# GpSimd waiting for the end of its own elementwise operations in a convolution-attention-MoE kernel

### What is the reference?

```python
xn = (x - run_mean[:, None, None]) * (inv * gamma)[:, None, None] + beta[:, None, None]
qkv = jnp.einsum('oc,bchw->bohw', qkv_w, xn) + qkv_b[:, None, None]
qkv = qkv.reshape(B, n, 3 * hd, H, W)          # B 16, n 4 heads, hd 32, H = W = 32
q, k, v = (qkv[:, :, :hd], qkv[:, :, hd:2 * hd], qkv[:, :, 2 * hd:])
attn = jnp.einsum('bnchw,bncyx->bnhwyx', q, k) / jnp.sqrt(jnp.float32(C))
attn = jax.nn.softmax(attn.reshape(B, n, H, W, H * W), axis=-1)
attn = attn.reshape(B, n, H, W, H, W)
av = jnp.einsum('bnhwyx,bncyx->bnchw', attn, v).reshape(B, C, H, W)
out = jnp.einsum('oc,bchw->bohw', out_w, av) + out_b[:, None, None]
return x + out
```

### Which lines change?

After each piece of `sum_pair`, GpSimd waits on a semaphore that this piece itself raises at its completion; before, the eight pieces followed each other with no wait. It likewise waits for its own subtraction in `split` and for its own product in `norm`. No operation, operand or order is changed.

```diff
+        part_summed = sem("part_summed")
...
                 g.tensor_tensor(part[:, 1, which, cols], qk[:, par, which, cols], part[:, 0, which, cols],
                                 ALU.subtract).then_inc(mid_ready, 1)
+                pool.wait_ge(mid_ready, parts_made(b, c))
...
                 for c in range(SUM_PARTS):
                     cols = slice(c * width, (c + 1) * width)
-                    last = g.tensor_tensor(even[:, cols], even[:, cols], odd[:, cols], ALU.add)
-                last.then_inc(summed, 1)
+                    piece = g.tensor_tensor(even[:, cols], even[:, cols], odd[:, cols], ALU.add)
+                    if c < SUM_PARTS - 1:
+
+                        piece.then_inc(part_summed, 1)
+                        pool.wait_ge(part_summed, (len(SUMMED) * n + i) * (SUM_PARTS - 1) + c + 1)
+                piece.then_inc(summed, 1)
+                pool.wait_ge(summed, len(SUMMED) * n + i + 1)
...
                 g.tensor_tensor(a, a, rden[:, :], ALU.mult).then_inc(norm_done, 1)
+                pool.wait_ge(norm_done, 2 * b + half + 1)
```

### Where does the old version spend its time?

How to read it: one execution, slowest core, us unless ns; L and a number is a source line. 1 busy time by engine, 2 the same in 40 slices (tenths; PEclk the granted TensorE clock), 3 DMA queues, 4 the chain that set the end, 5 groups by cost and what they waited for, 6 DMA issues and landing times.

```text
span 2229.9 us, 38139 instructions
## 1 busy us (share of the span) xinstructions
PE 1738.5 (78%) x11103; PEld 871.2 (39%) x11256; DVE 1376.2 (62%) x3701; ACT 1071.1 (48%) x1898; POOL 1434.0 (64%) x1779
## 2 busy tenths in 40 slices
PE   5999898898888988888888888875337776777744
PEld 2233333333333233333333333333236665566632
DVE  5676877686776868677686766854433333333335
ACT  1565655555455555555455455562124454454432
POOL 1686586876968778696776958776445554555530
PEclk7999999999999999899899989996568878987865
DMA  2220220202203022030202202010333333222249
GB/s 64 58 58 10 58 76 23 76 14 75 78 14 83 16 76 58 34 83 16 76 13 76 78 14 74 6 38 31 103 87 113 111 118 106 75 79 75 75 147 321
DMA packets 130824, 155.20 MB, mean 70 GB/s; under 512 B 19678, under 2 KB 93170, under 8 KB 130688
## 3 DMA queue, kind: packets, MB, share of 16 engines
q1 hardware_dynamic: 113408, 117.76, 19.1%
q0 software_dynamic: 16896, 35.69, 4.7%
q10 hardware_dynamic: 384, 0.00, 0.0%
HBM read 65.03 MB, written 55.84 MB: 54 GB/s over the span
## 4 chain that ended last, share of the span: by engine, by line
PE 49%; issue 13%; DVE 13%; another core or an unknown queue 8%; POOL 6%; ACT 5%; SPq 4%; DMA 1%; DVEq 0%; ACTq 0%; POOLq 0%
PE psum L1573 8%; PE psum L1620 7%; PE psum L1593 7%; PE psum L1683 6%; DVE rowmax L1198 6%; PE psum L1670 5%; PE psum L1554 4%; PE psum L1421 3%; POOL probs L624 2%; PE psum L1428 2%; PE psum L1576 2%; PE psum L1659 1%; PE psum L1471 1%; SPq L530 1%
## 5 line engine op out<-in xcount | busy, mean ns | idle before, releaser
L1198 DVE TENSOR_REDUCE rowmax<-psum 128x1 f32<-128x512 f32 x1024 | 669.0, 680 | 298.8 <-PE psum L1620 170.7
L1620 PE MATMUL psum<-arena 128*128 128x512 bf16 x872 | 334.2, 407 | 100.7 <-DVE rowmax L1198 70.7
L797 ACT ACTIVATE probs<-psum 128x1024 f32<-128x1024 f32 x256 | 251.1, 1021 | 202.1 <-PE psum L1576 190.1
L797 ACT ACTIVATE arena<-psum 128x1024 f32<-128x1024 f32 x256 | 252.8, 1021 | 177.1 <-PE psum L1576 173.8
L610 POOL DMA_INDIRECT sorted_scratch<-rows,slot_idx x256 | 250.9, 980 | 90.6 <-issue 69.2
L1620 PEld LDWEIGHTS psum<-arena 128*128 128x128 bf16 x1024 | 92.4, 101 | 545.2 <-DVE rowmax L1198 367.3
L1573 PE MATMUL psum<-qk 32*128 32x512 f32 x2048 | 298.3, 652 | 8.3 <-ACT probs L797 4.3
L1683 PE MATMUL psum<-probs 128*128 x1088 | 183.8, 323 | 97.0 <-ACT probs L866 97.0
L624 POOL TENSOR_TENSOR probs<-probs 128x256 f32<-128x256 f32 x352 | 243.6, 728 | 19.2 <-PE psum L1593 15.2
L624 POOL TENSOR_TENSOR arena<-arena 128x256 f32<-128x256 f32 x352 | 243.9, 730 | 14.2 <-PE psum L1593 10.2
L1683 PEld LDWEIGHTS psum<-probs 128*128 128x128 f32 x1088 | 172.3, 233 | 126.0 <-issue 118.7
(11 more groups left out here) (203 smaller groups left out, 2767.0 us busy)
## 6 DMA issues: line engine op xcount, KB each, us to landing
arena<-part SPq DMA_DIRECT2D x256, 128.0 KB, 2.7
qk<-sorted_scratch SPq DMA_DIRECT2D x136, 144.0 KB
probs<-y_scratch SPq DMA_DIRECT2D x64, 256.0 KB, 4.7
x_in<-in_x_dram SPq DMA_DIRECT2D x16, 512.0 KB, 3.5
x_res<-in_x_dram SPq DMA_DIRECT2D x16, 512.0 KB
t_scratch<-t SPq DMA_DIRECT2D x16, 512.0 KB
arena<-t_scratch SPq DMA_DIRECT2D x8, 1024.0 KB
out_dram<-probs SPq DMA_DIRECT2D x32, 256.0 KB, 5.1
```

Of the source, the lines that this page charges most:

```text
L797: a.activation(group[:, 2 * i:2 * i + 2, :].rearrange("p s n -> p (s n)"), st_pair[i], ACT.Exp, scale=float(C) ** -0.5).then_inc(exp_done, 1)
L1198: v.tensor_reduce(rowmax[:, half, kh, h, j:j + 1], ps[:, :], AX.X, ALU.max)\
L1620: t_.matmul(ps[:, :], qs1[:, par, h, qb * P:(qb + 1) * P], ks1[:, par, h, kh * HALF:(kh + 1) * HALF], start=True, stop=True)\
```

### How long did it take before?

| | |
|---|---|
| time, median of 3 runs | 2243.34 us (2236.1 to 2248.45) |
| the profiled execution's own time | 2231.67 us |
| span of the profiled execution | 2229.9 us |
| TensorE / VectorE / ScalarE / GpSimd busy | 78% / 62% / 48% / 64% of the span |
| attention stage, stretch 800 to 1200 us: TensorE / VectorE / ScalarE / GpSimd busy | 346.79 / 288.86 / 211.41 / 303.32 us of 400 |
| granted TensorE clock in that stretch | 0.92 of full speed |
| chain of waits that ended last | TensorE 49%, issue 13%, VectorE 13%, unknown queue 8%, GpSimd 6% |

### What happened to the run time?

The kernel needs nearly the same time, 0.39% less.

| | before | with the change |
|---|---|---|
| median | 2244.4 us (30 runs, 2229.49 to 2258.49) | 2234.89 us (30 runs, 2227.16 to 2246.88) |
| ratio | | 0.9961, 95% interval 0.9945 to 0.9976 |
| profiled execution, span | 2229.9 us | 2239.6 us |
| end of the last exponential (end of attention) | 1512.8 us | 1514.1 us |

The kernel became faster by 0.4%, where 2% slower was forecast. The two profiled executions stand the other way round from the medians: 8.4 us of their difference lies behind the attention stage, in code that the change does not touch (717.1 and 725.5 us). They are therefore read image by image, not by their spans. Attention itself ends 1.3 us later in the profiled execution after the change, so this pair shows how the time moved inside the images, and not the whole gain of 9.5 us between the medians.

What follows compares the result with a forecast made beforehand. Within an image TensorE and VectorE alternate as the limit, but once per image everything waits on GpSimd's fourth split. 2.6 plus 0.4 us is 3.0 per image, 48 in all, taken as 45: 2288 us, range 2262 to 2325.

Steps and rivals of the forecast that it cites:

- most of 45 us: Whole kernel: 3.0 us per image, 48 us in all, taken as 45 us; 2.6 us of each image's from two sums and four splits.
- A wait costs 0.13 us: On GpSimd: a 0.09 us gap before the waiting operation plus about 0.04 us of lost overlap.
- a sum of eight 1.04 us: On GpSimd: the cost of the waits in one sum of eight pieces, at 0.13 us a wait.
- the four splits take 2.6 us longer: GpSimd, first cast to last split: two sums and four splits on the path, 2.1 + 0.5 = 2.6 us.
- The further 0.4 us: GpSimd ahead of the first cast: two sums and a product, 2.2 us, mostly absorbed by 1.85 us idle, leaving 0.4.
- GpSimd gets about 9 us more per image: Eight sums, four splits and two products: some 9 us more work per image, about 145 us over 16 images, the ceiling.
- The stall of VectorE until 893.42 us: VectorE idle 3.55 us before its row maxima, taken as waiting for stacking DMAs after the fourth split; its delay enters the period.
- the forecast 3.0 us per image: Delay on the path per image: 2.6 us from first cast to last split plus 0.4 us ahead of it.
- Later denominators could wait for a sum: Elsewhere in the image, despite GpSimd's idle time before its linear-attention products, later denominators could wait; no size given.
- engines may catch up: Against such waits, TensorE and VectorE may catch up after a stall; no separate size given.
- The strongest way to the other side: Stall bound by something other than the splits, GpSimd's idle time swallowing the waits: about 2246 us; chance of same 0.09.

### Why was the prediction wrong?

**The main cause of the outcome.** The waits delayed GpSimd's first scatters (indirect DMAs) of each image by 4 us, from 32.8 to 36.8 us after the last exponential of the image before. In the kernel before, these scatters met the 16 stacking DMAs of SyncE's queue and the load and store behind them, and TensorE then completed its matmuls up to 5 us late, with VectorE and ScalarE waiting for it. The step that holds this stretch fell from 9.98 to 8.24 us on the mean of twelve images, 21 us in all. Some 17 us went back in the rest of these images, 6 us in their first part (up to the seventh of an image's 16 pairs of exponentials) and 13 us in their last (behind the twelfth pair), less 2 us gained between (the mean of these images is 95.49 us before and 95.18 after; the medians of the kernels are 2244.4 and 2234.89 us). The splits, whose delay was forecast to cost most of 45 us, cost at most 6 us. With idle memsets ahead of the scatters and not one sum waited for, the scatters started equally late and the kernel took 0.9834 of its time; with the scatters moved behind the stacking DMAs by a table entry alone it took 0.958. The change gained less because it delayed the stacking DMAs too, by 2.1 us. What is shown is that the place of the scatters sets this step; that it is the source of the whole 9.5 us between the medians is not, as the two profiled executions differ by only 3.7 us in these images.

Point by point:

- *A wait costs 0.13 us, a sum of eight 1.04 us, and the four splits take 2.6 us longer from the first cast to their end.* Right in kind, slightly large: eight sums went from 5.52 to 6.40 us (0.11 us a wait), and the stretch from 18.35 to 20.48 us, 2.13 us. The further 0.4 us forecast for the sums ahead of the first cast did not come: the first split ends 9.5 us after the last exponential of the image before in both kernels. The Trainium skill, page "GPSIMD Engine Reference", section 2.1 Instruction dispatch, says that completion gates what waits on the instruction's semaphore and does not hold back the next GpSimd instruction. By that, unwaited sums may overlap and waited ones may not; the trace agrees, with a pitch of 0.69 us against a length of 0.728 us before, and 0.80 us after.
- *GpSimd gets about 9 us more per image.* A term was missing: an indirect DMA straight behind a waited sum starts 0.8 us after it, where it followed with at most 0.16 us idle before. Over the whole kernel this came to 31.4 us in 39 places.
- *The stall of VectorE until 893.42 us, 3.55 us long, is the wait for the stacking DMAs, so a delay of the fourth split goes straight into the period.* This is the step that failed. The profile only said "remote"; the wait was for a matmul of TensorE that completed late, on a stack that had long landed. Counted from the last exponential of the image before, the DMAs' landings say that head 0 of the stack was there at 30.7 us and first read at 32.6 us: 1.9 us of slack. After the change it landed at 32.9 us and the matmul waited 0.19 us. When the fourth split alone was delayed by 3.4 us, the matmul came 1.5 us late and the kernel took 1.0023 of its time (0.9994 to 1.0053); part of that delay was given back, as the scatters behind the split moved too and the step from the seventh to the eighth pair of exponentials fell by 1.2 us. Of the forecast 3.0 us per image, 0.3 to 0.5 were real: the first part of an image, up to its seventh pair of exponentials, grew from 35.95 to 36.46 us.
- *Later denominators could wait for a sum; against that, engines may catch up.* The first half happened: waits of denominator matmuls for sums rose from 25.4 to 78.6 us, matmul and weight-load queues counted apart, with some 2.3 us or more of TensorE's time in each of eight images. It is the largest new wait, and it was left without a number. How much of it reached the time is not shown: the stretch that holds it, from the eighth to the twelfth pair of exponentials, did not grow (27.01 and 26.88 us), and the next one did (22.55 and 23.60 us).
- *What was missing altogether:* what a later GpSimd does to its own DMAs. The prediction spoke of GpSimd as a supplier of sums and splits, and not as the engine that sets when 16 scatters per image enter the DMA queues.
- *The strongest way to the other side* named in the prediction was that the stall is bound by something other than the splits and that idle time swallows the waits, at 2246 us. The first half of that happened; the gain was not in it.

What stays open. Waits in only the five later sums of an image also made the kernel faster, 0.9875 on one chip and 0.9949 on another, although the first scatters kept their place. These waits are part of the change, so some of its gain may come from them, and the gains do not add up: these waits alone and those ahead of the scatters alone (0.9929) each gained at least as much as both together (0.9961). The later waits moved the second run of scatters from 45.9 to 47.5 us, and the step behind it became shorter, but whether that is all of it the runs do not tell. And why TensorE completes late when scatters meet the stacking DMAs is not visible in the records, which show started matmuls and late semaphores. It is not the stacks alone: with idle work ahead of the scatters 1.7 us stretches of the same kind stood where the stacks had landed. And the sum of such stretches does not order the kernels: it was 10.9 us with the fourth split alone later, which gained nothing, and 30.4 us with that idle work. The Trainium skill, page "SBUF — State Buffer", section "Who interferes with whom", states that DMA never contends with a compute engine. By that rule, which is about the ports of SBUF, the scatters' place would not matter to TensorE; here the step depended on it by 4.6 us per image (9.98 and 5.38 us). The measurement decides that there is a dependence, and does not show whether it arises at SBUF or on the way of the semaphores.

### What carries over to other kernels?

A wait whose end the profile calls "remote" is not yet a wait for the DMA that one has in mind: compare the landing of that DMA with the start of its first reader, and take the difference as the slack before pricing a delay. When a change slows an engine that also issues DMAs, list the DMAs behind it and what they will run beside. And if such a change gains although it only adds waiting, look for the collision that it moved; moving it on purpose was worth ten times as much here (4.2% against 0.4%), part of which came from sums that GpSimd then made earlier.

### What did the runs show of the hardware?

- Scatters issued by GpSimd while SyncE's queue was filling the stacks went with late completions on TensorE. The step from the seventh to the eighth pair of exponentials took 9.98 us with the scatters 32.8 us after the last exponential of the image before, and 5.38 us with them 41.4 us after it; images 1 and 2, which have no scatters, took 4.69 and 5.37 us in the kernel before. In images 3 to 14 the three engines stood still together for 36 us in stretches over 0.8 us, and in none once the scatters were moved.
- A stand-still can be paid twice: right behind one of 3.5 us the granted clock was 0.50 for 3.6 us. From 100 us to 60 us before the last exponential half clock lasted 164 us in the kernel before, 113 us with the change and 96 us with the scatters moved. The two sums do not always go together: with the fourth split alone later the stretches summed to 10.9 us, and half clock still lasted 164 us.
- A wait of GpSimd for its own elementwise operation cost 0.11 us when another such operation followed, and 0.8 us when an indirect DMA followed.
- Thirteen GpSimd memsets of 128x128 elements with a wait after each took 3.34 us, 0.26 us apiece.
